# A graph layer and a 16-expert mixture on one core: PE signals by a drain, gathers without waits for landings

### What does this kernel compute?

```python
h   = layernorm(x)                                   # (128, 128, 128)
h   = einsum('bnm,bmd->bnd', adj, h) + eps * h
h   = silu(rmsnorm(h @ W1 + b1) * rms_weight)        # 512 wide
x   = x + h @ W2 + b2
u   = layernorm(x)
top_v, top_i = top_k(u @ gate_w + gate_b, 2)         # 2 of 16 experts
y_e = relu(u @ w1[e] + b1[e]) @ w2[e] + b2[e]        # 256 wide, e in top_i
y   = u + sum(softmax(top_v) * y_e over the two)
out = x + layernorm(y) * gamma + beta
```

### What does the change do?

Two things. On PE, the semaphore increments `t_tr`, `t_h` and `t_o` move from the last matmul of each step to a drain instruction behind it. On POOL, the gathers of groups below `ALONE` no longer wait after each four of them for landings, nor for the landing of the group before; `ALONE` is gone, and with it the wait of group 24 for all tiles, which the last entry of `SEGS`, group 29, keeps.

```diff
-ALONE = MIXED + 1
             for g in range(NG):
-                if g == 0 or g in SEGS or g == ALONE:
-                    pool.wait_ge(t_out, needs[len([c for c in SEGS if c <= g or g == ALONE])])
+                if g == 0 or g in SEGS:
+                    pool.wait_ge(t_out, needs[len([c for c in SEGS if c <= g])])
                 if g % PG == 0:
                     pool.wait_ge(place_done, g // PG + 1)
                 if g >= RINGM:
                     pool.wait_ge(p_n, g - RINGM + 1)
-                if 1 <= g < ALONE:
-                    pool.wait_ge(moe_in[(g - 1) % RINGM], 16 * GB * TOPK * ((g - 1) // RINGM + 1))
                 pool.nop(nofuse=True)
                 for n in range(GB * TOPK):
-                    if g < ALONE and n and n % BURST == 0:
-                        pool.wait_ge(moe_in[g % RINGM], 16 * (GB * TOPK * (g // RINGM) + n))
                     nc.gpsimd.indirect_dma_start(
 ...
                     for a in range(TH):
-                        last = nc.tensor.transpose(tut_ps[n % 2][:, a * P:(a + 1) * P], tin[:, k, a, 0:D],
+                        nc.tensor.transpose(tut_ps[n % 2][:, a * P:(a + 1) * P], tin[:, k, a, 0:D],
                                                    ident[:])
-                    last.then_inc(t_tr, 1)
+                    pe.drain().then_inc(t_tr, 1)
 ...
-                    last.then_inc(t_h, 1)
+                    pe.drain().then_inc(t_h, 1)
 ...
-                    last.then_inc(t_o, 1)
+                    pe.drain().then_inc(t_o, 1)
```

More of the change, by code:

```diff
@@ L664, in tile_step @@
                     for c in range(FC):
-                        last = nc.tensor.matmul(hid_ps[n % 2][:, c * TILE:(c + 1) * TILE],
+                        nc.tensor.matmul(hid_ps[n % 2][:, c * TILE:(c + 1) * TILE],
                                                 wts[:, k, c * P:(c + 1) * P], tut[:, n % 2, :],
                                                 start=True, stop=True)
-                    last.then_inc(t_h, 1)
+                    pe.drain().then_inc(t_h, 1)
                 n = t - 1
@@ L679, in tile_step @@
                         for c in range(FC):
-                            last = nc.tensor.matmul(exp_ps[n % 2][:, a * D:(a + 1) * D],
+                            nc.tensor.matmul(exp_ps[n % 2][:, a * D:(a + 1) * D],
                                                     hid[:, n % 2, c, a * P:(a + 1) * P],
```

### What did one profiled run look like?

The page is one execution under the profiler, slowest core; times in us unless marked ns, Lnnn a source line. Parts: engine busy times, 40 slices in busy tenths (PEclk is TensorE's granted clock), DMA queues, the critical chain, the costliest instruction groups (busy, mean ns, idle before and its releaser), DMA issues. The chain is left out here.

```text
span 980.1 us, 15762 instructions
## 1 busy us (share of the span) xinstructions
PE 773.3 (79%) x3649; PEld 506.0 (52%) x3650; DVE 595.8 (61%) x2164; ACT 552.1 (56%) x1123; POOL 506.7 (52%) x539
## 2 busy tenths in 40 slices
PE   5999999999999989867679888889889888872000
PEld 3455555555555545435457666667667666652000
DVE  2677777877677757763646554565766655443233
ACT  3898999999889969763213222444444444332221
POOL 2016666566656546666201555555555545557774
PEclk9999999999999989986979999999999999976555
DMA  5444444444334311132555666667777776653222
GB/s 156 158 167 145 144 145 149 144 144 147 134 129 147 133 50 46 45 110 68 152 146 153 168 169 176 170 185 198 201 197 203 203 203 190 172 147 106 83 79 82
DMA packets 136676, 140.76 MB, mean 144 GB/s; under 512 B 18323, under 2 KB 112291, under 8 KB 136358
## 3 DMA queue, kind: packets, MB, share of 16 engines
q1 hardware_dynamic: 117750, 102.67, 35.2%
q0 software_dynamic: 16384, 34.11, 12.2%
q10 hardware_dynamic: 2480, 3.34, 1.1%
HBM read 74.57 MB, written 65.49 MB: 143 GB/s over the span
## 5 line engine op out<-in xcount | busy, mean ns | idle before, releaser
L495 POOL DMA_INDIRECT dispatched<-rows,slot_i x256 | 246.9, 964 | 220.6 <-issue 154.1
L518 POOL DMA_INDIRECT work<-results,place x184 | 182.3, 991 | 193.8 <-issue 69.0
L825 ACT ACTIVATE hid<-bank,wts 128x256 f32<-128x256 f32 x286 | 119.4, 471 | 280.6 <-PE bank L665 172.6
L665 PE MATMUL bank<-tut,wts 128*128 128x256 f32 x572 | 158.8, 402 | 38.5 <-DVE tut L1221 29.4
L1243 DVE SCALAR_TENSOR_TENSOR tout<-bank,gate,tin 128x128 f32<-128x128 f32 x274 | 83.5, 346 | 161.2 <-PE bank L680 87.0
L680 PE MATMUL bank<-w_all,hid 128*128 x1144 | 172.4, 296 | 0.0
L680 PEld LDWEIGHTS bank<-w_all,hid 128*128 128x128 f32 x1144 | 144.5, 198 | 18.0 <-issue 1.8
L665 PEld LDWEIGHTS bank<-tut,wts 128*128 128x128 f32 x572 | 102.7, 200 | 54.4 <-DVE tut L1221 35.0
L544 PE MATMUL bank<-agg,w_sb 128*128 128x512 f32 x256 | 128.1, 624 | 0.0
L559 PE MATMUL bank<-work,w_sb 128*128 128x512 f32 x256 | 119.4, 610 | 3.8 <-ACT work L810 2.7
L518 POOL DMA_INDIRECT rows<-results,place x72 | 70.7, 982 | 48.9 <-issue 27.3
(11 more groups left out here) (190 smaller groups left out, 1004.4 us busy)
## 6 DMA issues: line engine op xcount, KB each, us to landing
tin<-dispatched SPq DMA_DIRECT2D x143, 132.0 KB
wts<-in_w_exp SPq DMA_DIRECT2D x143, 129.0 KB
results<-tout SPq DMA_DIRECT2D x26, 704.0 KB
results<-tout SPq DMA_DIRECT2D x137, 128.0 KB
xs<-in_x SPq DMA_DIRECT2D x32, 256.0 KB
adj_sb<-in_adj_t SPq DMA_DIRECT2D x32, 256.0 KB
out<-agg SPq DMA_DIRECT2D x32, 256.0 KB
dispatched<-rows,slot_i POOLq DMA_INDIRECT x256
```

The lines of the kernel that those rows point to most:

```text
L495: nc.gpsimd.indirect_dma_start(dispatched, bass.IndirectOffsetOnAxis(slot_i[:, k, n:n + 1], 0), rows[:, k, n // TOPK, n % TOPK, :], None). ...
L518: nc.gpsimd.indirect_dma_start(moe_of(g)[:, n // TOPK, n % TOPK, :], None, results, bass.IndirectOffsetOnAxis(place[:, g, n:n + 1], 0)).th ...
L665: last = nc.tensor.matmul(hid_ps[n % 2][:, c * TILE:(c + 1) * TILE], wts[:, k, c * P:(c + 1) * P], tut[:, n % 2, :], start=True, stop=True)
L825: last = nc.scalar.activation(hid[:, n % 2, c, :], hid_ps[n % 2][:, c * TILE:(c + 1) * TILE], ACT.Relu, bias=wts[:, k, F + c:F + c + 1], s ...
```

### How long did it take before?

| | before |
|---|---|
| median of 3 runs | 984.46 us (980.79 to 992.49) |
| the profiled execution, its own time | 982.0 us |
| its span in the profile | 980.1 us |
| PE busy | 773.3 us, 79% |
| DVE busy | 595.8 us, 61% |
| ACT busy | 552.1 us, 56% |
| POOL busy | 506.7 us, 52% |

### What did the forecast say?

The prediction took PE to bound the tile stage and gathers the stretch behind the last tile. From 984 us it took 52 for fewer gathers and added 24 for drains: 956 us, range 915 to 1,002.

### Did it help?

Run time went up by 59.7%.

The changed kernel takes 1,568.02 us (median of 10 runs, 1,563.73 to 1,575.69) against 983.81 us of the kernel before in the same comparison (10 runs): a ratio of 1.597, 95% interval 1.593 to 1.602. It is 584 us slower, and the whole loss lies in the tile stage: the last tile is evicted 636 us later, and what follows is 46 us shorter.

The account below looks back on a forecast made before the run.

Parts of the forecast that it names:

- What a drain costs: PE in the tile stage: 0.15 us per drain, 0.45 a tile, less 0.28 idle; 24 us added over 139 tiles.
- The clock, which the prediction left at its full value: PE in the tile stage: 53.9 of 60 us busy at full clock, one tile 2.7 us; no lower clock priced.
- The strongest way to the other side: Tile stage: each drain exposes 0.27 us, idle absorbs nothing; 113 us added against 52 won, 1,045 us; slower 0.25.
- Waits for landings that "bind little": POOL's gathers in the tile stage: the 9 buffers pace them anyway, so removing these waits changes little; no size given.
- bursts: Tile stage: without waits, gathers come in bursts against the tile loads, with DMA engines 74% busy; no size given.
- The moved wait, 52 us off the end: Behind the last tile: wait for all tiles moves from group 24 to 29; three groups remain instead of eight, 52 us saved.

### Why was the prediction wrong?

The prediction was 956 us, 915 to 1,002, with faster as the likeliest case; measured were 1,568 us. The main cause is the drains: put into the kernel before by themselves, with the gathers untouched, they raise 988.7 to 1,519.2 us. The rest comes from the gathers, which by themselves raise 980.4 to 1,113.3 us. The two do not add up (530 and 133 are more than 584): beside the drains the gathers cost 1,568.0 - 1,519.2 = 49 us more (two series, in which the kernel before took 983.8 and 988.7 us). In the profiles of these two kernels the tiles end 83 us later with the gathers changed (1,533.67 against 1,450.86 us), and what follows is 29 us shorter. What makes the difference is long stops: 21 steps from one tile's eviction to the next are over 1.5 us longer than the typical 6.77 us, by 114 us in all, against 2 steps and 19 us with the drains alone.

- **What a drain costs.** Each drain was put at 0.15 us, an estimate that no row gave, so 0.45 us a tile, of which 0.28 us of idle time would absorb the most: 24 us in all. This is the step that failed most; the drains alone cost 530 us. PE idled 0.98, 0.32 and 0.33 us behind the three drains, no part of it absorbed, since with the drains PE sets the pace of the tiles: DVE and ACT wait for its drains. About three quarters of the longest gap was a register load (the offset of the tile's expert) that PE's sequencer used to do ahead, while matmuls were queued; issued ahead of another drain it shrank the gap to 0.23 us and the kernel to 1,489.4 us. The Trainium skill's page "TensorE: Matmul & The Clock Gate", section "Step-by-step: what each phase is for", says that the sequencer goes on to the next instruction while the array still drains, so that the end of one matmul overlaps the start of the next; the gaps of 0.32 us where the drains forbid it agree.
- **The clock, which the prediction left at its full value.** In the changed kernel PE's granted clock is 0.50, the 1.2 GHz level, through the whole tile stage, and the first product of a tile takes 2.04 us instead of 1.03. This is no property of a drain: with a block of extra matmuls before every sixth tile the same steps between the same drains ran at full speed right behind a block, a tile in 4.48 us instead of 6.77, and the kernel with more to do took 1,447.7 us instead of 1,519.2. With the gathers changed and only one drain a tile left, the clock stayed about where it was without drains (0.866 and 0.845 on the mean) and the kernel was 37 us slower than without it, 0.26 us a tile at most. So of the 4.4 us between a tile at full clock without drains (2.38 us) and one with three at half clock (6.77), 2.1 us is what the drains cost at full clock and 2.3 us the half clock that they bring. The Trainium skill's page "TensorE: Matmul & The Clock Gate", section "What's actually happening", says that the held-back clock is the default state and that activity releases it; that the clock rose behind the blocks agrees.
- **The strongest way to the other side** was three drains that expose 0.27 us each, 0.8 us a tile, 1,045 us. It looked at the right part of the kernel, but the same drains cost 2.1 us a tile at full clock, and the lower clock was not in it.
- **Waits for landings that "bind little".** The step held that the 9 buffers pace the gathers anyway. They do not: with the waits for landings taken out and no drains, the kernel took 1,113.3 us instead of 980.4. POOL then waits 276 us for tiles and only 17 us for free buffers, and issues whole bursts as soon as a segment of tiles is done. While a burst runs, PE's signals reach DVE and ACT late: in one of 16 gathers DVE evicted a product 17.1 us after PE had ended it by the profile. The tile stage stops: DVE's waits of this kind add up to 178 us instead of 32, and those of ACT, which waits there for PE alone, to 221 us instead of 18. The landing of a result store, for which DVE also waits, was not what held it: that wait never lasted over 0.06 us. The prediction had named bursts, but against the tile loads and as a small matter; PE waited 3.3 us for those.
- **The moved wait, 52 us off the end.** The mechanism was there: from the last tile's eviction to the end it is 37 us instead of 83, 46 us gained, near the 52. But the step took it to come from the wait for all tiles alone. With that wait moved and the waits for landings kept, the kernel took 1,007.1 us against 988.7, because POOL then gets to group 24 only when the tiles are over, and gathers five more groups at 13.5 instead of 10.3 us. So the short tail is had only where the waits for landings are gone, and with them gone come the long stops.

Left open: why PE's signals come late while gathers are issued without a pause. The runs show when it happens, not why; the ends of matmuls are modelled in the profile, so it does not tell a late signal from late work, and no run with other lengths of burst was made. Nor was a run made with two drains a tile, so how many it takes to hold the clock down is not known.

### What carries over to other kernels?

A drain in the inner loop of the engine that sets the pace can be paid three times: the empty pipeline, the sequencer's own work that no longer runs ahead, and on PE a lower clock for all matmuls around it, which here was 2.3 of 4.4 us a tile; let the last matmul carry the signal. A wait that paces a DMA queue looks idle in the profile but may be what keeps the hand-overs between the engines on time: before it is taken away, look at what the engines do in a stretch where that queue runs without a pause. A wait that the profile puts down to no engine need not be one for a DMA: look for a second engine that goes on in the same moment, and at what the two both wait for. And price PE's standstills with the clock at both levels, since many small ones can hold it down where no engine is slow.

### What did the runs show of the hardware?

- Standstills of 0.32, 0.33 and 0.98 us in each tile kept PE at half clock (granted 0.50) from the first tiles to the last; with the gap of 0.98 us cut to 0.23 it still did not rise. With one standstill of 0.35 us a tile full clock held for up to 51 us on end (905.9 to 957.1 us).
- The clock rose while a block of 16 matmuls without a gap ran and stayed up for about two tiles of 4.5 us each.
- In a burst of 16 indirect gathers, one each 1.25 us, signals of PE were seen late: DVE took up a product 17.1 us after PE had ended it by the profile, and in a longer burst DVE stood still for 29 us, with the DMA engines 24% busy (1,002 to 1,031 us). With a wait for landings after each four gathers no such stop on DVE was longer than 4.1 us.
- A bare drain costs the same as one that signals: 1,567.7 and 1,568.0 us.
